# A four-layer decoder on one core per batch item: the last cross-attention scored by key, its slopes in bf16 parts, and the first stage, the hinge layer and the memory layer reordered

## The chip, the cores and the metric

The kernel runs on the 8 cores of one Trainium2 chip. Each core takes one batch item of 128 tokens by 128 features and computes the whole decoder for it; nothing passes between cores, and all weights are loaded by each core for itself. The metric is the device time in microseconds (us) of the slowest core; lower is better.

## The reference, cut to what matters

Four layers, each of self-attention, cross-attention with the context, and a feed-forward part, each with a layer norm ahead of it. The parts that the change touches:

```python
# L0 self-attention: heads of 8 mapped to latents of 32, rotary, causal softmax
q_lat = q @ q2l_w.T + q2l_b;  k_lat = k @ kv2l_w.T + kv2l_b;  v_lat = v @ kv2l_w.T + kv2l_b
q_lat = q_lat * cos + _rotate_half(q_lat) * sin
k_lat = k_lat * cos + _rotate_half(k_lat) * sin
q_for_k = q_lat @ wqk_w.T + wqk_b
att = softmax(where(causal, einsum('bhql,bhkl->bhqk', q_for_k, k_lat) * L ** (-0.5), -inf))
y = (att @ v_lat) @ l2o_w.T + l2o_b;  return y @ cproj_w.T + cproj_b
# L0 feed-forward: 64 hinge functions
s = einsum('btd,dm->btm', x, Win) + bin_
g = einsum('btmh,mh->btm', relu(s[..., None] * W1 + b1), W2) + b2
out = einsum('btm,md->btd', g, Wout) + bout
# L1 "attention": two cumulative memories, blended by a gate
blended = bw[..., 0:1] * pos_ret + bw[..., 1:2] * kv_ret
# L3 cross-attention, 16 heads of 8, with linear slopes
attn = einsum('bhqd,bhkd->bhqk', Q, K) * scale
bias = slopes[:, None, None] * (-abs(pos[None, :] - pos[:, None]))
out = softmax(attn + bias) @ V;  return out @ Wo + bo
```

## The kernel before, in words

Every engine has its program written out by hand: a list of stages, each with a function for VectorE (DVE), ScalarE (ACT), GpSimd (POOL) and TensorE (PE). An engine runs the functions of all stages one after the other, and the engines wait for each other through one counting semaphore each (`pe_done`, `act_done`, `vec_done`, `pool_done`). So what stands ahead of an instruction in its engine's list always runs first. Loads are issued at the start from SP's and ACT's queues, one per pack of weights (`C`, `Q`, `R`, ...), with one semaphore per pack.

Stages in order: L0a (`latent_stage`), L0x, L0f (`hinge_ffn`), L1a (`phase_memory`), L1x, L1f, L2a (a recurrence of 128 steps, some 74 us), L2x, L2f (experts), L3a, L3x, L3f. Each but L0a starts with layer norm statistics on DVE (`ln_vector`, L200: BN_STATS), two small activations on ACT (L217, L219), the normalised tile (L206) and its transposition on PE (`ln_tensor`, L242).

- **Fills.** `fill` (L230) issues matmuls of zeros, 128x512 in bf16, whose result nobody reads. They keep PE at work where it would wait. `FILLS` says how many stand at each place.
- **An attention by key** (L0a, L0x, L1x, L3a). PE scores four groups of four heads by query (L397: banks 0 to 3), from which DVE takes the lowest of each row (L491, four reductions; the scores are negated). PE scores the same again with keys on partitions (L406, banks `TURNED`). POOL splits the lowest values of groups 0 to 2 in two bf16 halves (L472, L474), DVE those of group 3; PE subtracts them by matmul (`shift`, L417). ACT takes the exponent of a whole bank at once (L460, four in all), and PE sums (L424) and weighs with the values (L432) with no transposition of the probabilities. The inverse of the sums is Ln and Exp on ACT (L499, L501), and the product on DVE (L506) goes into the last matmul (L896).
- **L3x before the change** is scored by query alone: the slopes are an f32 table that PE adds by identity matmuls (`fill_mask`, L265, L268), the exponent is taken head by head (L341, 16 activations with a sum each), and PE transposes the probabilities (L293, L299), DVE copies them out of PSUM (L350, L366), and PE weighs them (L307). The residual and the bias row go into the sum by matmul ahead of the query (`start_sum`, L248, L250).
- **L0a.** PE maps the 128 features of q and k to latents with block maps that come whole from pack `R` (`rope`, L718), twice each (plain and with halves swapped); DVE multiplies by the tables and adds biases (L659: `q_first`, `q_second`, `k_lat`, `k_swap`) and adds the k pair (L663). PE maps q by `wqk` (L762), adds causal masks to the four score banks (L387) and to the four turned banks (L391), and scores (L775 by query, L406 by key). The context is transposed ahead of the ropes (L747), and the values (L757) behind them.
- **L0f.** POOL shapes the hinge weights (L1001 to L1006) during L0x and L0f, then makes the key blocks of L1x (L593). PE sums residual (L248), bias row and the constant part of the hinges (L250) and the eight hinges (L1069).
- **L1a.** DVE multiplies `ret_cos` by `w_pos` (L1127) and waits for ACT's `root` (L1129) ahead of the last products (L1131 to L1134).

## Time and profile before

| what | value |
|---|---|
| median of 3 runs | 210.23 us (209.55 to 210.25) |
| the profiled execution: its own time | 210.12 us |
| its span on the slowest core (core 2) | 208.3 us; 1.8 us lie around it |
| spans of the 8 cores | 205.6 to 208.3 us |
| busy, share of the span | PE 93%, weight loads 49%, DVE 48%, ACT 40%, POOL 14% |
| matmuls, DVE, ACT, POOL instructions | 2492, 282, 295, 72 |
| moved by DMA | 9.24 MB |

How to read it: a timeline row has the start from the span's first instruction, the duration of the merged stretch, engine, line, operation, tiles, shapes, the count (x8) and, in brackets, how long the engine was idle before and who ended that. PE's rows count weight loads (PEld) apart; an f32 matmul shows as two passes. PE's busy time includes fills, so 93% does not mean that PE bounds the kernel. A stage lasts from the start of one L200 to the start of the next.

### The profile page before, as it was taken

What the parts mean: (1) busy time and instruction counts of PE and PEld (TensorE: products, weight loads), DVE (VectorE), ACT (ScalarE), POOL (GpSimd) and SP (SyncE); (2) the same over time, 40 slices, a digit from 0 to 9 for tenths busy, and PEclk for the clock granted to TensorE, in tenths of its full rate; (3) what the DMA queues carried; (4) which work ended last, traced back from release to release, by engine and by line L of the source; (5) the groups of instructions that cost most, each with busy time, mean ns of one, the idle gap of its engine ahead of it and who ended that gap; (6) DMA issues with size and microseconds to landing.
All of it is one profiled execution on the core that took longest, in us unless ns stands there. A gap on an engine that the chain in (4) does not pass through costs nothing.

```text
span 208.3 us, 5757 instructions; the slowest of 8 cores (205.6 to 208.3 us)
## 1 busy us (share of the span) xinstructions
PE 193.3 (93%) x2492; PEld 101.6 (49%) x2492; DVE 99.3 (48%) x282; ACT 83.3 (40%) x295; POOL 29.4 (14%) x72
## 2 busy tenths in 40 slices
PE   7999999999897899999999999999999998998973
PEld 2748666865483343333334333333574373854431
DVE  2167363647555733500704997000714955336654
ACT  3224525885145362333332333333555451519230
POOL 5002239069220001000001000000300000100000
PEclk9999999999999999999999999999999999999999
DMA  6992000499300000000000000000000000000000
GB/s 117 269 311 92 3 0 3 156 327 269 164 3 0 0 3 0 3 3 3 0 3 5 5 0 3 3 3 0 3 3 0 0 0 3 0 3 0 0 0 14
DMA packets 2191, 9.24 MB, mean 44 GB/s; under 512 B 243, under 2 KB 1267, under 8 KB 1779
## 3 DMA queue, kind: packets, MB, share of 16 engines
q1 hardware_dynamic: 1878, 8.55, 13.5%
q8 instruction: 19, 0.31, 0.7%
q10 hardware_dynamic: 288, 0.33, 0.6%
q14 instruction: 6, 0.05, 0.1%
HBM read 8.82 MB, written 0.07 MB: 43 GB/s over the span
## 4 chain that ended last, share of the span: by engine, by line
PE 80%; DVE 10%; ACT 3%; issue 3%; DMA 1%; POOL 1%; DVEq 0%; POOLq 0%
PE psum L236 16%; PE psum L1463 15%; PE psum L230 7%; PE psum L417 5%; PE psum L1700 3%; PE psum L424 2%; PE psum L397 2%; PE psum L406 2%; DMA residual<-in_x 1%; PE psum L265 1%; PE psum L1710 1%; PE psum L432 1%; PE psum L242 1%; DVE normed L206 1%; PE psum L1682 1%
## 5 line engine op out<-in xcount | busy, mean ns | idle before, releaser
L236 PE MATMUL psum<-zeros 128*32 128x320 bf16 x250 | 54.0, 297 | 0.0
L1442 ACT ACTIVATE scratch<-psum 128x1 f32<-128x1 f32 x128 | 21.9, 171 | 48.2 <-PE psum L1463 47.6
L1463 PEld LDWEIGHTS psum<-scratch,weights_L 128*32 128x32 f32 x1016 | 20.0, 108 | 43.2 <-ACT scratch L1442 42.5
L230 PE MATMUL psum<-zeros 128*128 128x512 bf16 x133 | 36.2, 399 | 1.0 <-DVE zeros L641 1.0
L1463 PE MATMUL psum<-scratch,weights_L 128*32 128x1 f32 x1016 | 30.8, 181 | 2.0
L230 PEld LDWEIGHTS psum<-zeros 128*128 128x128 bf16 x133 | 13.1, 104 | 15.0 <-issue 4.1
L460 ACT ACTIVATE probs<-psum 128x512 f32<-128x512 f32 x20 | 11.1, 598 | 19.0 <-PE psum L417 19.0
L186 ACT ACT_TABLE_LOAD x12 | 15.4, 1283 | 1.8 <-PEq L1985 1.6
L236 PEld LDWEIGHTS psum<-zeros 128*32 128x32 bf16 x250 | 15.5, 96 | 0.0
L491 DVE TENSOR_REDUCE lowest<-psum 128x4 f32<-128x512 f32 x20 | 12.5, 684 | 6.1 <-PE psum L397 4.1
L417 PE MATMUL psum<-minus,lowest 128*128 128x128 bf16 x160 | 11.1, 220 | 0.2 <-POOL lowest L474 0.2
L593 POOL TENSOR_TENSOR key_blocks_L<-keysT_L,weights_C 128x512 f32<-128x512 f32 x4 | 4.2, 1038 | 49.3 <-DVE keysT_L L580 29.6
L417 PEld LDWEIGHTS psum<-minus,lowest 128*128 128x128 bf16 x160 | 9.0, 98 | 2.1 <-POOL lowest L474 0.5
L217 ACT ACTIVATE log_var<-moments,ln_eps 128x1 f32<-128x1 f32 x11 | 3.2, 294 | 15.9 <-DVE moments L202 15.4
L472 POOL CAST lowest<-lowest 128x4 bf16<-128x4 f32 x15 | 2.8, 188 | 40.6 <-DVE lowest L491 39.4
L1700 PE MATMUL psum<-weights_M,normedT_padded 128*128 128x512 f32 x16 | 7.4, 604 | 0.0
L341 ACT ACTIVATE probs<-psum,lowest 128x128 f32<-128x128 f32 x16 | 5.6, 377 | 3.4 <-DVE lowest L355 3.4
L933 DVE COPY raw_qT<-psum 128x120 f32<-128x120 f32 x1 | 0.3, 282 | 13.3 <-PE psum L910 13.3
L424 PE MATMUL psum<-probs,sum_blocks 128*32 128x128 f32 x160 | 6.3, 276 | 0.0
L469 POOL TENSOR_SCALAR lowest<-lowest,rstd_wide 128x4 f32<-128x4 f32 x3 | 0.9, 298 | 35.4 <-DVE lowest L491 35.4
L206 DVE TENSOR_SCALAR normed<-psum,moments,rstd 128x128 f32<-128x128 f32 x9 | 3.7, 410 | 4.5 <-ACT rstd L219 4.5
L200 DVE BATCH_NORM_STATS2 stats<-psum 128x6 f32<-128x128 f32 x9 | 2.7, 300 | 6.1 <-PE psum L896 2.3
(412 smaller groups left out, 290.0 us busy)
## 6 DMA issues: line engine op xcount, KB each, us to landing
weights_L<-in_L SPq DMA_DIRECT2D x1, 2369.0 KB, 11.4
weights_M<-in_M SPq DMA_DIRECT2D x1, 2248.0 KB, 18.6
weights_X<-in_X SPq DMA_DIRECT2D x1, 1153.0 KB, 12.8
weights_L<-in_L SPq DMA_DIRECT2D x1, 613.0 KB, 9.7
weights_X<-in_X SPq DMA_DIRECT2D x1, 527.0 KB, 8.0
weights_L<-in_L SPq DMA_DIRECT2D x1, 448.0 KB, 13.1
weights_R<-in_R SPq DMA_DIRECT2D x1, 256.0 KB, 5.8
weights_V<-in_V SPq DMA_DIRECT2D x1, 224.0 KB, 6.4
```

What stands on the lines that cost most here:

```text
L186: act.preload_act_table_set(name)
L206: vec.tensor_scalar(normed[:], source, moments[:, 0:1], rstd[:], ALU.subtract, ALU.mult).then_inc(vec_done, V.step(f"{s}.xn"))
L230: pe.matmul(target, zeros16[:], over_slots(zeros16[:])[:, 0:target.shape[-1] // T], start=True, stop=True)
L236: pe.matmul(psum[32 * j:32 * j + 32, n, 0:5 * 64], zeros16[:, 0:32], zeros16[:, 0:64].unsqueeze(1).broadcast_to([128, 5, 64]), start=True, ...
L341: last = act.activation(probs[:, g, j], score_bank(g, j), ACT.Exp, bias=lowest[:, h:h + 1], scale=-1.0, accum_out=sums[:, h:h + 1])
L417: last = pe.matmul(scores_of(g)[:, j], lowest16[:, part, h:h + 1].broadcast_to([128, T]), minus16[:], start=False, stop=part == 1, skip_gr ...
L424: last = pe.matmul(psum[LAT * j:LAT * j + LAT, 2, 0:128], sum_blocks[:, LAT * g:LAT * g + LAT], probs[:, g, j], start=g == 0, stop=g == RO ...
L460: act.activation(probs[:, g].rearrange("p j k -> p (j k)"), bank(TURNED[g]), ACT.Exp, scale=-1.0).then_inc(act_done, A.step(f"{s}.exp{g}"))
L491: vec.tensor_reduce(lowest[:, SLOTS * g:SLOTS * g + SLOTS], slots(bank(g)), AXIS_X, ALU.min).then_inc(vec_done, V.step(f"{s}.lowest{g}"))
L1442: act.activation(states[:, t:t + 1], bank(2)[:, t:t + 1], ACT.Tanh).then_inc(state_made, 1)
L1463: last = pe.matmul(psum[32 * j:32 * j + 32, 2, t:t + 1], W("L2", "wh", 32 * j, 32), states[:, t - 1:t], start=False, stop=True, skip_group ...
L1700: pe.matmul(hidden_bank(e), normedT, W("M2", "experts", e * 2 * EH, 2 * EH), start=False, stop=True).then_inc(pe_done, P.step(f"{s}.hidden ...
```

## The change

1. **L3x by key.** The by-query softmax and its helpers are gone, and L3x runs like the other attentions. The slopes are three bf16 parts (the second and third for even heads alone, as those of odd heads are powers of two), added by matmuls with the bf16 identity (`alibi_parts`, L267 and L270 of the changed kernel): two parts to each by-query bank ahead of the transposition, and three to the turned banks at four places. The output bias is added to the residual on POOL, and the residual goes into the sum behind the weighing.
2. **L0a.** `Q` is loaded from SP's queue and `C` from ACT's; `R` shrinks from 256 KB to 131 KB and is the third load of SP's queue instead of the fourth; the context comes behind `V0`. The block maps are built on POOL from 32-column maps (two new products, in `scratch[8]`). PE does k ahead of q, moves one bias product ahead and the context's transposition behind the masks, the values ahead of the k ropes; two turned masks stand behind the scores by query and two directly ahead of their shifts.
3. **L0x and L0f.** The constant part of the hinges is a matmul in L0x with a copy on ACT, 1 fill instead of 7 ahead of L0x's transposition; POOL adds `bout` to it and the whole to the residual, and L0f's sum waits for that instead of adding two products.
4. **L1a.** `ret_cos * w_pos` goes from DVE to ACT; the wait for `root` moves behind the products of the key sums. One fill more ahead of the transposition and one behind.

What stands on PE in L3x, from the last matmul of L3a to the last of L3x; before:

```order
L896 MATMUL psum<-weights_L,resultT 128x128
L268 MATMUL psum<-weights_L,weights_C 128x256 x2
L265 MATMUL psum<-weights_L,weights_C 128x512
L242 MATMUL psum<-weights_C,normed 128x128
L248 MATMUL psum<-residual,weights_C 128x128
L250 MATMUL psum<-rows,ones 128x128
L862 MATMUL psum<-normedT_padded,weights_L 128x128
L265 MATMUL psum<-weights_L,weights_C 128x512
L277 MATMUL psum<-key_blocks_L,qT 128x256 x2
L280 MATMUL psum<-key_blocks_L,qT 128x512
L265 MATMUL psum<-weights_L,weights_C 128x512
L280 MATMUL psum<-key_blocks_L,qT 128x512 x2
```

and now, from the transposition on (10 matmuls of L267 and L270 like those below stand ahead of it):

```order
L243 MATMUL psum<-weights_C,normed 128x128
L770 MATMUL psum<-normedT_padded,weights_L 128x128
L267 MATMUL psum<-weights_L,ident 128x512
L270 MATMUL psum<-weights_L,ident 128x2x128 x2
L277 MATMUL psum<-key_blocks_L,qT 128x512 x4
L267 MATMUL psum<-weights_L,ident 128x512
L270 MATMUL psum<-weights_L,ident 128x2x128 x2
L286 MATMUL psum<-qT,key_blocks_L 128x128 x16
L302 MATMUL psum<-minus,lowest 128x128 x24
L267 MATMUL psum<-weights_L,ident 128x512
L270 MATMUL psum<-weights_L,ident 128x2x128 x2
L302 MATMUL psum<-minus,lowest 128x128 x8
```

The residual's sum no longer stands between transposition and query, the transpositions of probabilities are gone, and one group of slopes stands ahead of the last eight shifts.

PE in L0a around the scores, before:

```order
L762 MATMUL psum<-scratch,weights_V 64x512 x2
L387 MATMUL psum<-causal,ident 128x512 x3
L391 MATMUL psum<-ident,causal 128x512 x4
L387 MATMUL psum<-causal,ident 128x512
L775 MATMUL psum<-scratch 128x128 x16
L406 MATMUL psum<-scratch 128x128 x16
L443 MATMUL psum<-residual,weights_C 128x128
L417 MATMUL psum<-minus,lowest 128x128 x32
```

and now:

```order
L675 MATMUL psum<-scratch,weights_V 64x512 x2
L258 MATMUL psum<-causal,ident 128x512 x3
L682 MATMUL psum<-weights_C,context 128x128
L258 MATMUL psum<-causal,ident 128x512
L689 MATMUL psum<-scratch 128x128 x16
L262 MATMUL psum<-ident,causal 128x512 x2
L286 MATMUL psum<-scratch 128x128 x16
L328 MATMUL psum<-residual,weights_C 128x128
L302 MATMUL psum<-minus,lowest 128x128 x16
L293 MATMUL psum<-ident,causal 128x512
L302 MATMUL psum<-minus,lowest 128x128 x8
L293 MATMUL psum<-ident,causal 128x512
```

Four masks that stood ahead of the scores (L391) stand behind them now (L262, L293); the context's transposition stands ahead.

POOL from the end of L0x to the start of L1a, the piece that L0f's sum waits for now:

```order
L907 TENSOR_SCALAR small<-weights_X 128x8
L910 TENSOR_TENSOR small<-small,weights_X 128x8
L912 TENSOR_SCALAR scratch<-weights_X 128x128 x8
L957 TENSOR_TENSOR scratch<-scratch,weights_X 128x128
L478 TENSOR_TENSOR key_blocks_L<-keysT_L,weights_R 128x512
L962 TENSOR_TENSOR residual<-residual,scratch 128x128
L1098 TENSOR_TENSOR residual<-residual,normed 128x128
```

L957 and L962 are new, on either side of the key blocks that stood there before.

The diff, cut to its core:

```diff
-    "U": [("lat_k", 128), ("l2o", ROUNDS * LAT), ("wv", D), ("v_b", 1)],
-    "R": [("q_first", 128), ("q_second", 128), ("k_lat", 128), ("k_swap", 128)],
-    "L0": [("both", T), ("cos", T), ("sin", T)],
+    "U": [("lat_k", 128), ("l2o", LAT), ("wv", D), ("v_b", 1)],
+    "R": [("q_maps", 2 * LAT), ("k_maps", 2 * LAT), ("slot", SLOTS), ("less", 2), ("both", T)],
+    "L0": [("cos", T), ("sin", T)],
...
-FILLS = dict(turned=1, ropes=2, recurrence=3, rstd=1, scaled=1, start=9, norm=7, lines=3, mask=3, q=2, score0=0, score1=0, score2=0, turn0=0, turn1=0,
-             weigh0=2, turn2=0, weigh1=0, turn3=2, step=2, experts=4, logits=1, memory=2, waves=6,
+FILLS = dict(turned=2, ropes=3, recurrence=3, behind=1, rstd=1, scaled=1, start=8, norm=7, lines=3, mask=3, q=2, score0=0, score1=0, score2=0, turn0=0, turn1=0,
+             weigh0=2, turn2=0, weigh1=0, turn3=2, step=2, experts=4, logits=1, memory=3, memory_turned=1, waves=6,
...
+        def alibi_parts(pe, n, g, parts, first=True):
+            tile = W("L3", "alibi").bitcast(BF16)
+            pe.matmul(bank(n), ident16[:], tile[:, g * FF:g * FF + FF], start=first, stop=False, skip_group_check=True)
+            for part in range(1, parts):
+                at = ROUNDS * FF + ((part - 1) * ROUNDS + g) * FF // 2
+                pe.matmul(slots(bank(n))[:, 0:SLOTS:2], ident16[:],
+                          tile[:, at:at + FF // 2].rearrange("p (j k) -> p j k", j=SLOTS // 2), start=False, stop=False,
                           skip_group_check=True)
...
+                if g in late_alibi:
+                    alibi_parts(pe, turned[g], g, ALIBI_PARTS, False)
+                if late_mask is not None and g not in masked:
+                    pe.matmul(bank(TURNED[g]), late_mask[:], over_slots(ident16[:]), start=False, stop=False,
+                              skip_group_check=True)
...
-                act.dma_start(weights["Q"][:], packs["Q"]).then_inc(loaded["Q"], 16)
+                act.dma_start(weights["C"][:], packs["C"]).then_inc(loaded["C"], 16)
...
+                pool.wait_ge(loaded["R"], 16)
+                pool.tensor_tensor(
+                    head_maps[:, 0:256].rearrange("p (j m l) -> p j m l", j=SLOTS, m=2),
+                    W("R", "q_maps").rearrange("p (m l) -> p m l", m=2).unsqueeze(1).broadcast_to([128, SLOTS, 2, LAT]),
+                    slot_mask.unsqueeze(2).unsqueeze(3).broadcast_to([128, SLOTS, 2, LAT]), ALU.mult).then_inc(
+                    pool_done, G.step(f"{s}.q_maps"))
+                pool.tensor_tensor(
+                    head_maps[:, 256:512].rearrange("p (m j l) -> p m j l", j=SLOTS, m=2),
+                    W("R", "k_maps").rearrange("p (m l) -> p m l", m=2).unsqueeze(2).broadcast_to([128, 2, SLOTS, LAT]),
+                    slot_mask.unsqueeze(1).unsqueeze(3).broadcast_to([128, 2, SLOTS, LAT]), ALU.mult).then_inc(
+                    pool_done, G.step(f"{s}.k_maps"))
...
-                by_key_turned_masks(pe, causal16, range(ROUNDS))
+                pe.wait_ge(loaded["ctx"], 16)
+                pe.transpose(context_bank, context[:], ident).then_inc(pe_done, P.step("contextT"))
...
+                by_key_turned_masks(pe, causal16, (0, 1))
+                pe.wait_ge(act_done, A.after("contextT"))
...
+                if alibi:
+                    pe.wait_ge(loaded["L3"], 16)
+                    for g in range(ROUNDS):
+                        alibi_parts(pe, g, g, 2)
+                    alibi_parts(pe, turned[0], 0, ALIBI_PARTS)
...
+                pool.wait_ge(act_done, A.after("L0x.hinge_bias"))
+                pool.tensor_tensor(hinge_bias, hinge_bias, W("X0", "bout"), ALU.add).then_inc(
+                    pool_done, G.step(f"{s}.bias"))
                 ahead_pool(pool, vec_done, V, "L1", s)
+                pool.wait_ge(act_done, A.after(f"{s}.residual"))
+                pool.wait_ge(pool_done, G.after(f"{s}.bias"))
+                pool.tensor_tensor(residual[:], residual[:], hinge_bias, ALU.add).then_inc(pool_done, G.step(f"{s}.residual"))
...
-                start_sum(pe, s, n, "hinge", [(W("X0", "b2", part=slice(0, M)).broadcast_to([M, T]),
-                                               W("X0", "wout", part=slice(0, M)))])
+                start_sum(pe, s, n, bias_added=True)
...
-                vec.wait_ge(vec_done, V.after(f"{s}.w_pos"))
-                ts(ret_cos, ret_cos, w_pos, None, ALU.mult).then_inc(vec_done, V.step(f"{s}.pos"))
-                vec.wait_ge(act_done, A.after(f"{s}.root"))
-                chain(tt(w_kv, w_kv, root, ALU.mult), "w_kv_root")
...
+                act.wait_ge(vec_done, V.after(f"{s}.w_pos"))
+                act.activation(ret_cos, ret_cos, ACT.Copy, scale=w_pos).then_inc(act_done, A.step(f"{s}.pos"))
...
                 sync.dma_start(residual[:], x_dram).then_inc(loaded["x"], 16)
-                sync.dma_start(weights["C"][:], packs["C"]).then_inc(loaded["C"], 16)
-                sync.dma_start(context[:], ctx_dram).then_inc(loaded["ctx"], 16)
+                sync.dma_start(weights["Q"][:], packs["Q"]).then_inc(loaded["Q"], 16)
                 sync.dma_start(weights["R"][:], packs["R"]).then_inc(loaded["R"], 16)
                 sync.dma_start(weights["L0"][:], packs["L0"]).then_inc(loaded["L0"], 16)
                 sync.dma_start(weights["V0"][:], packs["V0"]).then_inc(loaded["V0"], 16)
+                sync.dma_start(context[:], ctx_dram).then_inc(loaded["ctx"], 16)
```

## Rows read from the trace of the kernel before

**Rows 1.** The cores' spans and mean granted TensorE clock

```profile
core 1: 206.5 us, clock 0.991
core 2: 208.3 us, clock 0.999
core 5: 205.7 us, clock 1.000
```

**Rows 2.** The page, part 4: the chain that ended last, by engine

```profile
PE 80%; DVE 10%; ACT 3%; issue 3%; DMA 1%; POOL 1%; DVEq 0%; POOLq 0%
```

**Rows 3.** The timeline of core 2: starts of stages, L0a to L3f

```profile
3.86 0.29 DVE L200 BATCH_NORM_STATS2 stats<-residual 128x6 f32<-128x128 f32 x1 [2.64 <-DMA residual<-in_x]
...
23.25 0.30 DVE L200 BATCH_NORM_STATS2 stats<-psum 128x6 f32<-128x128 f32 x1 [0.58 <-PE psum L788]
...
34.80 0.30 DVE L200 BATCH_NORM_STATS2 stats<-psum 128x6 f32<-128x128 f32 x1 [0.58 <-PE psum L896]
...
53.52 0.30 DVE L200 BATCH_NORM_STATS2 stats<-psum 128x6 f32<-128x128 f32 x1 [0.58 <-PE psum L1251]
...
64.38 0.30 DVE L200 BATCH_NORM_STATS2 stats<-psum 128x6 f32<-128x128 f32 x1 [0.58 <-PE psum L896]
...
182.46 0.30 DVE L200 BATCH_NORM_STATS2 stats<-psum 128x6 f32<-128x128 f32 x1 [0.58 <-PE psum L896]
...
196.36 0.30 DVE L200 BATCH_NORM_STATS2 stats<-psum 128x6 f32<-128x128 f32 x1 [0.58 <-PE psum L896]
```

**Rows 4.** The timeline of core 2: L1x towards its sums, L3x's normalised tile

```profile
60.65 0.16 DVE L474 TENSOR_TENSOR lowest<-lowest 128x4 bf16<-128x4 f32 x1
...
61.42 0.43 PE L424 MATMUL psum<-probs,sum_blocks 128*32 128x128 f32 x8
...
183.57 0.41 DVE L206 TENSOR_SCALAR normed<-psum,moments,rstd 128x128 f32<-128x128 f32 x1 [0.60 <-ACT rstd L219]
```

**Rows 5.** The timeline of core 2: L0x up to its transposition

```profile
24.01 1.69 PE L230 MATMUL psum<-zeros 128*128 128x512 bf16 x7
...
25.53 0.27 PE L242 MATMUL psum<-weights_C,normed 128*128 128x128 f32 x1
```

**Rows 6.** The timeline of core 2: POOL in L0x and L0f, L0f's sum

```profile
25.22 0.41 POOL L481 TENSOR_TENSOR residual<-residual,weights_X 128x128 f32<-128x128 f32 x1 [0.19 <-ACT residual L225]
...
31.28 4.66 POOL L1006 TENSOR_SCALAR scratch<-weights_X 128x128 f32<-128x128 f32 x8
...
35.91 1.03 POOL L593 TENSOR_TENSOR key_blocks_L<-keysT_L,weights_C 128x512 f32<-128x512 f32 x1
...
37.19 0.27 ACT L225 COPY residual<-psum 128x128 f32<-128x128 f32 x1
...
37.64 0.39 PE L248 MATMUL psum<-residual,weights_C 128*128 128x128 f32 x2
...
38.78 2.05 PE L1069 MATMUL psum<-scratch 128*128 128x128 f32 x16
```

**Rows 7.** The timeline of core 2: L1a around the key sums

```profile
48.59 0.39 PE L1242 MATMUL psum<-scratch,weights_L 128*128 128x128 f32 x2
...
48.63 0.68 DVE L1127 TENSOR_SCALAR scratch<-scratch,small 128x128 f32<-128x128 f32 x1
...
49.42 0.29 DVE L1131 TENSOR_TENSOR scratch<-psum,scratch 128x128 f32<-128x128 f32 x1
```

**Rows 8.** The timeline of core 2: L0a, the turned k and the scores

```profile
14.13 0.69 DVE L663 TENSOR_TENSOR scratch<-scratch 128x512 f32<-128x512 f32 x1
...
15.61 1.17 PE L775 MATMUL psum<-scratch 32*128 32x128 f32 x32
...
20.29 0.42 PE L424 MATMUL psum<-probs,sum_blocks 128*32 128x128 f32 x8
```

**Rows 9.** The timeline of core 2: the fills at the start

```profile
0.97 4.02 PE L230 MATMUL psum<-zeros 128*128 128x512 bf16 x9 [0.97 <-DVE zeros L641]
```

**Rows 10.** Core 1, one stretch: busy PE, PEld, DVE, ACT, POOL; clock, DMA, GB/s

```profile
8.10:11.45 3.35, 3.35 (x38) 2.27 (x34) 1.79 (x3) 0.47 (x2) 0.45 (x1) 0.50 0.95 304
```

More of the change, by code:

```diff
@@ L39 @@
 MEANS_AT = 24
+ALIBI_PARTS = 3
 SUM_IN_FIRST_BANK = (0, 1, 4)
@@ L250, in start_sum @@
                 pe.matmul(out_bank(n), lhsT, rhs, start=False, stop=False)
-        def score_bank(g, j):
-            return slots(bank(5 if g == 0 and j >= SLOTS // 2 else g))[:, j]
-        PAIRS = [slice(0, SLOTS // 2), slice(SLOTS // 2, SLOTS)]
-        def pair_bank(half):
-            return slots(bank((0, 5)[half]))[:, PAIRS[half]]
-        def fill_mask(pe, g, lhsT, tile):
-            if g:
-                pe.matmul(bank(g), lhsT, tile, start=True, stop=False)
-            else:
-                for half in range(2):
-                    pe.matmul(pair_bank(half), lhsT, tile[:, PAIRS[half]], start=True, stop=False)
@@ L270, in softmax_tensor_scores @@
-        def softmax_tensor_scores(pe, s, keys, key_ready, filled, between=lambda g: None):
-            for g in range(ROUNDS):
-                if g == 0:
-                    key_ready(pe)
-                part = slice(LAT * g, LAT * g + LAT)
-                if g == 0:
-                    for half in range(2):
-                        pe.matmul(pair_bank(half), qT[part], keys[part, PAIRS[half]], start=not filled,
-                                  stop=True).then_inc(pe_done, P.step(f"{s}.scores0" + "ab"[half]))
-                else:
-                    pe.matmul(bank(g), qT[part], keys[part].rearrange("p j k -> p (j k)"), start=not filled,
-                              stop=True).then_inc(pe_done, P.step(f"{s}.scores{g}"))
-                between(g)
-                if g < ROUNDS - 1:
-                    fill(pe, bank(4), FILLS[f"score{g}"])
@@ L331, in softmax_scalar @@
-        def softmax_scalar(act, s, before=lambda g: None):
-            for g in range(ROUNDS):
-                before(g)
-                if g:
-                    act.wait_ge(vec_done, V.after(f"{s}.lowest{g}"))
-                for j in range(SLOTS):
-                    h = SLOTS * g + j
-                    if g == 0 and j % 2 == 0:
-                        act.wait_ge(vec_done, V.after(f"{s}.lowest0" + "ab"[j // 2]))
-                    last = act.activation(probs[:, g, j], score_bank(g, j), ACT.Exp, bias=lowest[:, h:h + 1],
-                                          scale=-1.0, accum_out=sums[:, h:h + 1])
-                    if g == ROUNDS - 1 and j == 1:
-                        last.then_inc(act_done, A.step(f"{s}.exp{g}a"))
-                last.then_inc(act_done, A.step(f"{s}.exp{g}"))
@@ L894, in tensor @@
-                fill(pe, bank(3 if alibi is None else 0), FILLS["result"])
+                pe.wait_ge(act_done, A.after(f"{s}.residual"))
+                if mask is not None:
+                    by_key_turned_masks(pe, mask, (2,))
+                pe.wait_ge(vec_done, V.after(f"{s}.q"))
+                if mask is not None:
+                    by_key_turned_masks(pe, mask, (1,))
+                key_ready(pe)
+                by_query_tensor(pe, s, keys, alibi or mask is not None)
+                if alibi:
+                    alibi_parts(pe, turned[2], 2, ALIBI_PARTS)
@@ new lines, in tensor @@
+                if mask is not None:
+                    by_key_turned_masks(pe, mask, (0, 3))
+                by_key_tensor(pe, s, lambda g, j: qT[LAT * g:LAT * g + LAT],
+                              lambda g, j: keys[LAT * g:LAT * g + LAT, j], table, range(ROUNDS) if mask is not None else (0, 1, 2) if alibi else (),
+                              n if o_b and not alibi else None, turned=turned,
+                              late_alibi=(3,) if alibi else ())
+                if alibi or not o_b:
+                    start_sum(pe, s, n, bias_row, bias_added=bool(o_b))
@@ L1826, in _pad, with _bf16_parts @@
     return np.concatenate([a, np.zeros((rows - a.shape[0], a.shape[1]), a.dtype)])
+def _bf16_parts(a, parts):
+    rest, out = a.astype(np.float32), []
+    for _ in range(parts):
+        bits = rest.view(np.uint32)
+        high = (bits + 0x7FFF + ((bits >> 16) & 1)) & np.uint32(0xFFFF0000)
+        out.append((high >> 16).astype(np.uint16))
+        rest = rest - high.view(np.float32)
+    rests = [x.reshape(T, H, T) for x in out[1:]]
+    assert not any(x[:, 1::2].any() for x in rests), "slopes of odd heads are powers of two"
+    out = out[:1] + [x[:, 0::2].reshape(T, -1) for x in rests]
+    return np.ascontiguousarray(np.concatenate(out, axis=1)).view(np.float32)
 def _stack(a):
```

272 lines of the change are left out of this document (99 added, 173 removed).

## The prediction

> **What bounds the kernel now.** I read first the cores' spans, since the slowest of eight is the metric: core 2 needs 208.3 us, core 5 only 205.7 [rows 1]. Then the chain of waits: PE has 80% of it [rows 2], but fills stand in that, so PE is named also where it only covers a wait. So I cut the timeline into stages by their first statistics [rows 3] and asked in each that the change touches what ends last. L3x lasts 196.36 − 182.46 = 13.90 us, L1x, an attention by key with its keys and bias ready, 64.38 − 53.52 = 10.86, L0x 34.80 − 23.25 = 11.55. L0a ends at 23.25, 19.39 after its first statistics at 3.86. These stages hang on waits between engines, not on throughput, and the change edits those waits. The sum is made against the profiled execution, 210.12 us (span 208.3 and 1.8 around it), 0.11 below the median of 210.23. What a measurement here can tell from no change is about 0.5%, 1.05 us.
>
> **L3x by key.** I take L1x as the pattern. From its statistics to its first matmul of sums pass 61.42 − 53.52 = 7.90 us, from there to the next statistics 64.38 − 61.42 = 2.96 [rows 3, 4]. The slopes come on top. A bf16 pass of 512 columns takes (1.69 − 0.38)/6, about 0.22 us, from seven fills in 1.69 with a last one of about 0.38 [rows 5]; a half pass I estimate at 0.11, so a full set of three parts (one whole, two halves) at 0.44. They stand in four places:
> - Ahead of the transposition: four whole with four halves, and one set, 4 × 0.33 + 0.44 = 1.76 us. The normalised tile is done at 183.57 + 0.41 = 183.98, 1.52 after the statistics began [rows 3, 4], and PE comes free some 0.2 before them. So they end just about when the tile is ready: 0 taken, at most 0.2.
> - Behind the query: one set where L1x has two fills: 0.
> - Behind the scores by query: one set, in the place of the residual's sum of L1x, which goes behind the weighing and lies beside the logarithm on ACT: 0.
> - Ahead of the last eight shifts: one set. In L1x DVE's last split ends at 60.65 + 0.16 = 60.81 and the sums start 0.61 later [rows 4], so PE goes from shift to shift and has no hole there. Full 0.44, at least 0.
>
> The other engines have no more to do than in L1x: POOL adds a bias to the residual and splits three groups, ACT has four exponents in place of sixteen. So 7.90 + 0.44 + 2.96 = 11.30, a gain of **2.60**. The bounds are 3.0 (the last set hidden) and 1.9 (half passes as dear as whole ones at the end, 0.88 for the set, and 0.2 late at the start).
>
> **L0x.** The seven fills from 24.01 on hold the transposition back to 25.53 [rows 5]. Now there stand a product of two f32 passes, some 0.38 as of the three such pairs of L0f between 37.64 and 38.78 [rows 6], and one fill of 0.22: PE is free at 24.61. L0x's tile is ready, by the same distance to the statistics as in L3x, at 23.25 + 1.52 = 24.77, so the transposition can start at 24.82. Gain **0.70**. That is what L0x is longer than L1x, too: 0.69. Bounds 0.5 and 0.7. The cover lost: ACT's copy of that product stands between the values and the sums of weights, and the query's scores wait for it, but they come over 1 us later.
>
> **L0f.** Four f32 passes leave the stretch between the residual's sum at 37.64 and the hinges at 38.78 [rows 6], 1.14 us or 0.38 a pair; the pair of the residual stays. New is a wait for POOL. POOL ends the hinge weights at 31.28 + 4.66 = 35.94; then 0.41 for the bias, as the add at 25.22, and 1.03 for the key blocks, to 37.38; ACT's copy of the residual ends at 37.19 + 0.27 = 37.46. The add ends at 37.46 + 0.41 = 37.87, and the sum starts as far behind it as now behind the copy, 0.18, at 38.05. The hinges start at 38.05 + 0.38 = 38.43, and the first ones are ready by then. Gain 38.78 − 38.43 = **0.35**. Bounds 0 (POOL late by as much) and 0.76 (no wait at all).
>
> **L1a.** DVE's product that goes to ACT takes 0.68 and ends at 48.63 + 0.68 = 49.31; the key sums end on PE at 48.59 + 0.39 = 48.98, and DVE takes them at 49.42 [rows 7]. Without it, it can take them at 49.02, 0.40 earlier; the product with the root, a column alone, moves between two of them, and I take 0.02 for it. Gain **0.38**, bounds 0.1 (ACT's copy late) and 0.44 (with PE's end). One more fill ahead of the transposition ends with the tile: 0.
>
> **L0a.** The scores start at 15.61 though k was turned at 14.13 + 0.69 = 14.82 [rows 8]: PE does four turned masks and the last straight one between. Now the scores follow k: 0.75 earlier. The ropes of q lose the context's transposition ahead of them and gain a fill, and k's products no longer wait for the copy of the values: 0.2. The input's 64 KB share the engines with C's 64 KB, no longer with Q's 132 KB: 0.2 of the 3.86. Behind the scores PE pays the masks back: four of 0.22 are 0.88 on the way to the sums, now 20.29 − 15.61 = 4.68; some 0.3 of it (an estimate) falls into the holes in which PE waits for DVE's lowest values between the shifts. So 0.56 goes back. Gain 0.75 + 0.2 + 0.2 − 0.56, about **0.6**. POOL's two map products, a quarter and a half of one of 1.03 each [rows 6], follow R's landing; R has 125 KB less and stands one place ahead, so I count them as hidden ahead of the ropes. Bounds −1.0 and +2.0, as core 5 ends 2.6 before core 2 with the same program [rows 1].
>
> A word of the Trainium skill speaks against the 0.2 of the input: "DMA: Bandwidth & Descriptors", section "Issuing engines are not separate DMA queues", says that loads issued by several engines run on the same sixteen and interleave. By that rule an exchange between SP's and ACT's queues brings the input nothing but its smaller neighbour, and without the 0.2 the sum would be 205.7. No row here shows the input alone.
>
> **The sum.** 2.60 + 0.70 + 0.35 + 0.38 + 0.6 = 4.63; 210.12 − 4.63 = **205.5 us**.
>
> **The rivals.**
> - *The clock settles the first stage otherwise.* The nine fills at the start take 4.02 us, 0.45 each [rows 9], twice the 0.22 of later, so PE starts at 1.2 GHz; core 1 fell back to it for all of 8.10 to 11.45 (granted clock 0.50) [rows 10]. Core 2 is 2.6 us behind core 5. With the first stage rearranged no core may be as late as core 2: half of the 2.6 more, 204.2. Chance 0.18. The Trainium skill, "TensorE: Matmul & The Clock Gate", section "What's actually happening", says that the throttled state is the default and activity releases it; by that the fill taken from the start speaks against this rival, and the fill added behind it for it.
> - *The small terms do not come.* The maps on POOL hold the ropes, and POOL the sum of L0f: L0a 0 and L0f 0, 206.4. Against it stands POOL's room in [rows 6]. Chance 0.20.
> - *L3x gives half.* The slopes ahead of the transposition are late and the late set is paid twice: 1.5 in place of 2.60, 206.6. Chance 0.08.
> - *Slower.* In L0x, L0f and L1a six fills and four passes leave PE, and it falls back to 1.2 GHz there and stays. Core 1 shows the price: one stretch of 3.35 at 0.50 and a span 0.8 above core 5's [rows 1, 10]. That is 0.24 a us; to lose 4.63 + 1.05 PE would have to stay low for over 24 us, and with 25, from L0x into L1a, it gives 211.5. Against it: the fills of L1a stay, and the mean clock of all three cores is 0.99 or more. Chance 0.04.
>
> **How the numbers follow.** Forecast 205.5 with 0.50 (205.0 to 206.0 by its small bounds). The range takes in the clock's 204.2 below and the two weaker cases above, 206.4 and 206.6: 203.9 to 206.9; what is left out is the slower case and the tails. Faster by over 0.5% are the forecast, three rivals but for a tail: 0.93. Within 0.5%: 0.04. Slower: 0.03.
>
> **What would show it.** In the changed profile L3x lasts 11.3 us, its sums start 8.3 after the statistics, and the last slopes stand between the third and the last shifts. L0x lasts 10.9, L0f 5.7; in L1a DVE takes the key sums within 0.1 of their end. In L0a the scores start with the end of the turned k. I am wrong if L3x lasts over 12, if PE waits for POOL ahead of the ropes, or if a core shows a granted clock of 0.50 behind 20 us.

## The result and the profile after

The changed kernel takes **206.91 us** (median of 4 runs, 206.39 to 207.88) against 210.24 of the kernel before (4 runs), a ratio of 0.985 with a 95% interval of 0.981 to 0.990. The forecast was 205.5, from 203.9 to 206.9: the sign is right, the gain is 3.3 us where 4.7 was wanted from the median, and the median stands 0.01 outside the range. Two steps took what is missing, L0a with the cores that stay at a low clock, and L1a. The profiled run took 207.14 us with a span of 205.3.

The cores' spans and mean granted clock of the changed kernel (to read against [rows 1]):

```profile
core 0: 205.3 us, clock 0.997
...
core 6: 203.4 us, clock 0.991
core 7: 201.6 us, clock 0.997
```

Cores 0 to 5 end at 204.9 to 205.3, core 7 at 201.6: the spread has grown from 2.7 to 3.7 us. The starts of stages on core 0 (timeline, DVE; they answer to [rows 3]; the row at 50.27 is the second norm of L1a, which stood at 50.65 on core 2 before):

```profile
2.83 0.29 DVE L201 BATCH_NORM_STATS2 stats<-residual 128x6 f32<-128x128 f32 x1 [1.60 <-DMA residual<-in_x]
...
23.88 0.30 DVE L201 BATCH_NORM_STATS2 stats<-psum 128x6 f32<-128x128 f32 x1 [0.58 <-PE psum L704]
...
34.78 0.30 DVE L201 BATCH_NORM_STATS2 stats<-psum 128x6 f32<-128x128 f32 x1 [0.58 <-PE psum L802]
...
40.49 0.30 DVE L201 BATCH_NORM_STATS2 stats<-psum 128x6 f32<-128x128 f32 x1 [0.60 <-PE psum L980]
...
50.27 0.29 DVE L1046 BATCH_NORM_STATS2 stats<-scratch 128x6 f32<-128x128 f32 x1
...
182.05 0.30 DVE L201 BATCH_NORM_STATS2 stats<-psum 128x6 f32<-128x128 f32 x1 [0.58 <-PE psum L802]
...
193.33 0.30 DVE L201 BATCH_NORM_STATS2 stats<-psum 128x6 f32<-128x128 f32 x1 [0.58 <-PE psum L802]
```

| stage | before, core 2 | after, core 0 | forecast of the step | measured |
|---|---|---|---|---|
| up to L0x's statistics | 23.25 | 23.88 | −0.6 | **+0.63** |
| L0x | 11.55 | 10.90 | −0.70 | −0.65 |
| L0f | 6.07 | 5.71 | −0.35 | −0.36 |
| L1a to its second statistics | 9.78 | 9.78 | −0.38 | **0.00** |
| L3x | 13.90 | 11.28 | −2.60 | −2.62 |
| span | 208.33 | 205.31 | −4.63 | −3.02 |

Three of five steps came within 0.05 us. In L0x, L0f and L3x, on core 0 (timeline):

```profile
24.64 0.48 PE L1653 MATMUL psum<-weights_X 64*128 64x128 f32 x2
...
25.05 0.39 PE L231 MATMUL psum<-zeros 128*128 128x512 bf16 x1
...
25.46 0.33 PE L243 MATMUL psum<-weights_C,normed 128*128 128x128 f32 x1
...
37.51 0.45 POOL L962 TENSOR_TENSOR residual<-residual,scratch 128x128 f32<-128x128 f32 x1 [0.21 <-ACT residual L226]
...
38.02 0.49 PE L251 MATMUL psum<-residual,weights_C 128*128 128x128 f32 x2 [0.23 <-POOL residual L962]
...
38.43 2.02 PE L980 MATMUL psum<-scratch 128*128 128x128 f32 x16
...
183.64 0.33 PE L243 MATMUL psum<-weights_C,normed 128*128 128x128 f32 x1
...
189.40 0.38 PE L267 MATMUL psum<-weights_L,ident 128*128 128x512 bf16 x1
...
190.37 0.42 PE L309 MATMUL psum<-probs,sum_blocks 128*32 128x128 f32 x8
```

L0x's transposition starts 1.58 after the statistics, when the tile is ready; L0f's sum waits for POOL's add, 3.24 after its statistics, as the sum of the prediction had it (38.05 − 34.80 = 3.25); L3x's sums start 8.32 after its statistics (8.34 foretold), the late slopes at 189.40 ahead of the last shifts.

**L1a.** DVE and POOL, then ACT at the stage's start, on core 0 (timeline; three answers):

```profile
48.71 0.29 DVE L1038 TENSOR_TENSOR scratch<-psum,scratch 128x128 f32<-128x128 f32 x1 [0.29 <-PE psum L1156]
...
49.12 0.52 DVE L1041 TENSOR_TENSOR small<-small 128x1 f32<-128x1 f32 x1
49.56 0.28 DVE L1043 TENSOR_TENSOR scratch<-scratch 128x128 f32<-128x128 f32 x1
...
49.02 1.93 POOL L435 TENSOR_SCALAR scratch<-scratch 128x512 f32<-128x512 f32 x1
...
39.83 1.28 ACT L187 ACT_TABLE_LOAD   x1
...
41.13 0.29 ACT L218 ACTIVATE log_var<-moments,ln_eps 128x1 f32<-128x1 f32 x1
```

DVE takes the key sums 48.71 − 40.49 = 8.22 after the statistics, before 49.42 − 40.87 = 8.55 [rows 7]: the gain of the step came, 0.33. Then the product with the root, a column, takes 0.52 (before, 0.15 at 49.23) and gives it all back. The other 0.05 of the forecast went at the start: L0f is shorter now, but ACT's table load still ends at 41.11, and the logarithm starts 0.64 after the statistics instead of 0.55.

**L0a.** PE and DVE on core 0, and the same lines on core 7 (timelines):

```profile
6.08 0.63 PE L636 MATMUL psum<-weights_U 128*128 128x32 f32 x2 [1.21 <-DMA weights_U<-in_U]
...
9.47 1.24 PE L626 MATMUL psum<-scratch 32*128 32x128 f32 x16
...
13.15 1.08 PE L675 MATMUL psum<-scratch,weights_V 128*64 128x512 f32 x4
...
14.80 0.69 DVE L553 TENSOR_TENSOR scratch<-scratch 128x512 f32<-128x512 f32 x1
...
15.54 1.17 PE L689 MATMUL psum<-scratch 32*128 32x128 f32 x32
...
20.93 0.43 PE L309 MATMUL psum<-probs,sum_blocks 128*32 128x128 f32 x8
```

```profile
4.61 0.47 PE L636 MATMUL psum<-weights_U 128*128 128x32 f32 x2
...
7.22 0.73 PE L626 MATMUL psum<-scratch 32*128 32x128 f32 x16
...
11.84 1.17 PE L689 MATMUL psum<-scratch 32*128 32x128 f32 x32
...
17.22 0.43 PE L309 MATMUL psum<-probs,sum_blocks 128*32 128x128 f32 x8
```

The ropes of q take 1.24 on core 0 and 0.73 on core 7, so core 0 is at 1.2 GHz there; the map at 13.15 is back at the pitch of 2.4 (1.08). PE stood still for 1.21 ahead of it all, for U, which landed 4.9 us after its issue (before, 4.2, with 192.5 KB against 144.5). The scores follow the turned k at once on both, 0.05 behind 14.80 + 0.69 = 15.49, and the sums come 5.38 later, before 4.68 [rows 8].

**Late cores.** Each execution tells the span of all 8 cores, so the runs hold far more than a median. I call a core late that ends over 2 us behind the earliest core of its kernel. Left out of these counts are core executions with a granted clock of about 0.96 for the whole run, which struck all kernels on one chip alike. Before: 63 of 316 late, the others at 205.85 in the mean, the late ones at 208.04. Changed kernel: 43 of 70 late, the others at 201.87, the late ones at 204.83. The metric is the slowest of eight, so one late core decides it, before as after.

Two kinds are counted together there, and the core's mean granted clock tells them apart. In every profiled run the late cores above 0.9935 show no low stretch and ran PE slowly from the start, as core 0 here; by that mark they are 36 of the 63 before, 34 of the 43 now. The late cores below it, 27 and 9, show a stretch at 0.50, as core 1 does in [rows 10]. The cut at 2 us passes through the second kind: at 1.5 us 96 of 316 would be late before, at 2.6 us 48, and of the changed kernel 45 and 39 of 70. So the first kind is the cleaner sign: 36 of 316 before, 34 of 70 now. The runs were taken on several chips, on which the kernel before had between 11 of 88 and 19 of 68 late.

### The profile page after: what moved, and what is told of

Read it like the earlier page. It is cut to its first block, busy times and chain, and to the rows that moved or that the text cites. A ratio compares the mean times of both kernels' runs of the same rounds, so it can differ in the third digit from the quotient of the medians.

```text
span 205.3 us, 5903 instructions; the slowest of 8 cores (201.6 to 205.3 us)
## 1 busy us (share of the span) xinstructions
PE 190.0 (93%) x2574; PEld 101.7 (50%) x2574; DVE 95.8 (47%) x274; ACT 81.3 (40%) x272; POOL 32.9 (16%) x83
## 3 DMA queue, kind: packets, MB, share of 16 engines
q1 hardware_dynamic: 1878, 8.55, 13.9%
## 4 chain that ended last, share of the span: by engine, by line
PE 79%; DVE 9%; ACT 4%; issue 4%; DMA 2%; POOL 1%; ACTq 0%; DVEq 0%; POOLq 0%
PE psum L237 17%; PE psum L1377 15%; PE psum L231 7%; PE psum L302 5%; PE psum L1614 3%; PE psum L309 3%; PE psum L277 3%; PE psum L286 2%; DMA weights_U<-in_U 2%; PE psum L317 2%; PE psum L1624 1%; PE psum L626 1%; PE psum L1596 1%; PE psum L770 1%; PE psum L980 1%
## 5 line engine op out<-in xcount | busy, mean ns | idle before, releaser
L231 PE MATMUL psum<-zeros 128*128 128x512 bf16 (+1 forms) x126 | 34.5, 401 | 1.0 <-DVE zeros L530 1.0
L345 ACT ACTIVATE probs<-psum 128x512 f32<-128x512 f32 x24 | 13.3, 598 | 23.0 <-PE psum L302 22.9
L231 PEld LDWEIGHTS psum<-zeros 128*128 128x128 bf16 x126 | 12.5, 105 | 13.7 <-issue 3.2
L376 DVE TENSOR_REDUCE lowest<-psum 128x4 f32<-128x512 f32 x24 | 15.0, 682 | 6.6 <-PE psum L277 5.3
L302 PE MATMUL psum<-minus,lowest 128*128 128x128 bf16 x192 | 13.2, 220 | 0.2 <-POOL lowest L359 0.2
L478 POOL TENSOR_TENSOR key_blocks_L<-keysT_L,weights_R 128x512 f32<-128x512 f32 x4 | 4.2, 1038 | 49.9 <-DVE keysT_L L465 29.6
L302 PEld LDWEIGHTS psum<-minus,lowest 128*128 128x128 bf16 x192 | 11.1, 98 | 2.0 <-POOL lowest L359 0.5
L357 POOL CAST lowest<-lowest 128x4 bf16<-128x4 f32 x18 | 3.4, 187 | 43.9 <-DVE lowest L376 42.4
L309 PE MATMUL psum<-probs,sum_blocks 128*32 128x128 f32 x192 | 7.6, 276 | 0.0
L391 DVE TENSOR_TENSOR resultT<-psum,inversesT 128x128 f32<-128x128 f32 x5 | 1.5, 292 | 13.0 <-PE psum L317 13.0
## 6 DMA issues: line engine op xcount, KB each, us to landing
weights_U<-in_U ACTq DMA_DIRECT2D x1, 144.5 KB, 4.9
```

The source lines that it names most:

```text
L231: pe.matmul(target, zeros16[:], over_slots(zeros16[:])[:, 0:target.shape[-1] // T], start=True, stop=True)
L302: last = pe.matmul(scores_of(g)[:, j], lowest16[:, part, h:h + 1].broadcast_to([128, T]), minus16[:], start=False, stop=part == 1, skip_gr ...
L309: last = pe.matmul(psum[LAT * j:LAT * j + LAT, 2, 0:128], sum_blocks[:, LAT * g:LAT * g + LAT], probs[:, g, j], start=g == 0, stop=g == RO ...
L345: act.activation(probs[:, g].rearrange("p j k -> p (j k)"), bank(turned[g]), ACT.Exp, scale=-1.0).then_inc(act_done, A.step(f"{s}.exp{g}"))
L376: vec.tensor_reduce(lowest[:, SLOTS * g:SLOTS * g + SLOTS], slots(bank(g)), AXIS_X, ALU.min).then_inc(vec_done, V.step(f"{s}.lowest{g}"))
L478: pool.tensor_tensor(key_blocks[pack][:], over_slots(keysT[pack][:]), slot_mask.unsqueeze(2).broadcast_to([128, SLOTS, T]), ALU.mult).then ...
```

## The experiments

All are edits of the changed kernel. Theory A: PE's idle stretch ahead of U keeps its clock low. Theory B: it is the ninth fill, taken from the start. Theory C: DVE's column product in L1a is slow because POOL works beside it. Theory D: late cores are more frequent now and dearer.

**Is the share of late cores real?** The changed kernel again, unedited.

> The changed kernel once more, for the share of cores that end late. So far 20 of its 32 core executions ended over 2 us behind the earliest, against 18 of 88 of the kernel before, and one late core of eight is enough for a late time. Theory D (late cores are more frequent in the changed kernel, and cost 2.7 us there against 2.2 before): 20 to 30 of 48 late again, nearly every execution has one, median 206.4 to 207.2. Rival (20 of 32 was chance): about 10 of 48.

23 of 38 late; the four runs in which all cores count took 206.67 to 207.97, median 207.8. The 20 of 32 was no chance; theory D holds.

**The ninth fill alone.**

```diff
-FILLS = dict(... start=8 ...)
+FILLS = dict(... start=9 ...)
```

> The changed kernel with the ninth fill given back at the start. In the changed kernel six of eight cores run PE at 1.2 GHz until 13.1 to 13.5 us, and on them PE is idle for 0.44 to 1.21 us between the first transposition and the landing of U (5.4 to 6.05). Theory A (that idle stretch keeps the clock low): the ninth fill ends at 4.99 in place of 4.57 and only holds the transposition 0.4 later, the idle time stays at 0.1 to 0.8, several cores stay late; the slowest core within 0.6 of the changed kernel's, 206.3 to 207.5. Theory B (the ninth fill itself is what the clock misses): at most one or two of eight cores are low until 13, L0a lasts 17.2 to 18.3 on the others, about 204.6.

13 of 48 late, 206.78. In count it goes the way of B, but five of six runs still had a late core, and the time hardly moved.

**The same fills, ahead of the wait for U.**

```diff
                 ln_tensor(pe, s, 0)
+                fill(pe, bank(7), FILLS["turned"])
                 pe.wait_ge(loaded["U"], 16)
...
-                fill(pe, bank(7), FILLS["turned"])
```

> The changed kernel with its two fills behind the first products of U moved ahead of the wait for U, so that PE does no more in all. Theory A (the idle stretch ahead of U keeps the clock low): no core has PE idle for over 0.4 us between 1 and 7 us, the granted clock rises to 1.00 by 6.6 on most cores and L0a lasts 17.3 to 18.5 there; about 204.7. Theory B (the missing ninth fill): nothing is changed, six of eight cores low until 13, 206.9.

10 of 48 late, 206.38: no more work for PE, a third of the share of late cores. The ninth fill is not the only thing that counts, so B alone falls. But core 3 of the profiled run had no idle stretch above 0.2 us there and was late all the same, so A in its plain form is weakened too.

**Q and C exchanged back.**

```diff
-                act.dma_start(weights["C"][:], packs["C"]).then_inc(loaded["C"], 16)
+                act.dma_start(weights["Q"][:], packs["Q"]).then_inc(loaded["Q"], 16)
...
-                sync.dma_start(weights["Q"][:], packs["Q"]).then_inc(loaded["Q"], 16)
+                sync.dma_start(weights["C"][:], packs["C"]).then_inc(loaded["C"], 16)
```

> The changed kernel with Q and C exchanged back: Q ahead of U on ACT's queue, C behind the input on SP's. Theory A with the order of loads as the cause of the late U: the input lands at 3.1 to 3.9 and U at 4.1 to 5.5 as in the kernel before, PE idles 0.5 at most, most cores rise by 6.6 us; about 205.2, the input's 0.3 given back. Rival (U's landing has nothing to do with the order): U at 5.4 to 6.05 as now, six of eight late, 206.9 to 207.2.

19 of 48 late, 206.47. U lands at 4.3 to 5.4, and late cores stay, though fewer. Neither side got its number. L0a's statistics start at 3.22 in the mean of the cores, against 3.02 in the ten profiled runs that load in the changed order (2.92 to 3.15) and 3.49 before: the exchange of Q and C is worth some 0.2 to the input.

**U first, nothing else** (U ahead of Q on ACT's queue, C on SP's).

> The changed kernel with nothing but the order of loads edited: U first on ACT's queue, Q behind it, C on SP's behind the input. Theory A (PE idle until U lands keeps the clock low): U lands at 3.3 to 4.0, the products of U stand right behind the transposition, and late cores become rare with no fill added, under 10 of 48, median 204.5 to 206.4. Rival (it is the amount of PE's work that counts, and U's landing only shifts it): 15 or more of 48 late as with Q and C exchanged (19 of 48), 206.5.

14 of 32 late, 206.55. U lands at 3.2 to 3.9. PE on core 0, which was late (timeline):

```profile
4.68 0.45 PE L243 MATMUL psum<-weights_C,normed 128*128 128x128 f32 x1
4.92 0.47 PE L636 MATMUL psum<-weights_U 128*128 128x32 f32 x2
5.38 0.28 PE L641 MATMUL psum<-weights_Q,weights_U 128*32 128x1 f32 x8
5.60 1.04 PE L231 MATMUL psum<-zeros 128*128 128x512 bf16 x2
...
8.21 1.24 PE L626 MATMUL psum<-scratch 32*128 32x128 f32 x16
...
11.91 1.98 PE L675 MATMUL psum<-scratch,weights_V 128*64 128x512 f32 x4
```

No wait for U is left, and the ropes still take 1.24. **Theory A falls** as the whole cause: a core stays slow without any wait for U. Whether 14 of 32 is fewer than 43 of 70 is not settled by so few.

**Fewer fills.** `turned=0` in place of 2.

> The changed kernel with the two fills behind U's first products taken away, the opposite direction. If what PE does between 1 and 8 us sets the clock, late cores are at least as many as in the changed kernel (20 of 32 and 23 of 38): 30 or more of 48, the early cores end no later or up to 0.4 earlier, median 206.6 to 207.8. Rival (fills there do nothing for the clock, their place ahead of U did): 20 to 30 of 48 late.

33 of 40 late, 206.59. The count speaks against the rival, but 11 of the 33 are cores with a low stretch: in the profiled run cores 5 to 7 fell to 0.50 between 7 and 14 us, and in the two profiled runs of the changed kernel none did there. Slow from the start were 22 of 40, hardly more than 34 of 70. So fills behind U's products seem to keep a core up more than to make it rise. What stands is a wider theory, which these runs support and do not prove: PE's work in the first microseconds counts, its amount and its place, and the idle wait for U is one of several stretches that lack it.

**L1a: POOL held back.**

```diff
+                if pack == "X1" and i == 1:
+                    engine.wait_ge(vec_done, V.after("L1a.blended"))
```

> The changed kernel with POOL's second rounding of the ternary weights held back (one wait more on POOL, ahead of L435) until the blended tile of L1a is made, so that POOL is idle during the product with the root (L1041, 128x1, 0.52 us with POOL's L435 beside it). Theory C (that product is slow because POOL works beside it): it takes 0.15 as L1129 did, the second statistics of L1a come 9.4 to 9.5 us after the first in place of 9.78. Rival (it is slow in itself, or waits for ACT): 0.52 and 9.78 stay.

DVE and POOL on core 0 (timeline):

```profile
45.81 0.15 DVE L1043 TENSOR_TENSOR small<-small 128x1 f32<-128x1 f32 x1
45.92 0.29 DVE L1045 TENSOR_TENSOR scratch<-scratch 128x128 f32<-128x128 f32 x1
...
46.76 1.93 POOL L437 TENSOR_SCALAR scratch<-scratch 128x512 f32<-128x512 f32 x1 [1.12 <-DVE scratch L1047]
```

The product takes 0.15, the second statistics come 9.47 after the first on every core. Theory C holds: 0.31 of the missing 0.38.

**Several at once**: ninth fill, fills ahead of U, L1a's product on ACT, and each group of slopes of L3x one place earlier.

```diff
+                act.activation(w_kv, w_kv, ACT.Copy, scale=root).then_inc(act_done, A.step(f"{s}.w_kv_root"))
...
+                if alibi:
+                    alibi_parts(pe, turned[1], 1, ALIBI_PARTS)
                 pe.wait_ge(vec_done, V.after(f"{s}.xnT"))
                 pe.matmul(q_bank, q, normedT, start=True, stop=True).then_inc(pe_done, P.step(f"{s}.q"))
                 if alibi:
-                    alibi_parts(pe, turned[1], 1, ALIBI_PARTS)
+                    pe.wait_ge(act_done, A.after(f"{s}.residual"))
+                    alibi_parts(pe, turned[2], 2, ALIBI_PARTS)
...
-                              late_alibi=(3,) if alibi else ())
+                              late_alibi=())
```

> The changed kernel with the ninth fill back, its two fills moved ahead of the wait for U, the product with the root in L1a on ACT (a column scaled by a column) and in L3x each group of slopes one place earlier: group 1 between transposition and query, 2 behind the query, 3 behind the scores by query, none ahead of the last shifts. Theory C: L1a's second statistics come at 9.45 in place of 9.78. On L3x: the late set of slopes costs its 0.44, so the stage falls from 11.28 to 10.85 as L1x; rival: the sets placed earlier push query or scores by as much, 11.2 or more. Clock: by the shares of either half alone (13 and 10 of 48), 4 to 8 of 48 core executions late; early cores at 201.0 in the mean; time 203.2 where no core is late, 205.9 where one is.

None of 28 late, on the chip where the changed kernel had 23 of 38; the only run in which all cores count took 204.11. L3x lasts 10.85. On core 5, with statistics at 179.10 and 189.96 (timeline):

```profile
181.06 0.38 PE L270 MATMUL psum<-weights_L,ident 128*128 128x256 bf16 x2
...
181.40 0.49 PE L772 MATMUL psum<-normedT_padded,weights_L 128*128 128x128 f32 x2
...
187.00 0.43 PE L309 MATMUL psum<-probs,sum_blocks 128*32 128x128 f32 x8
```

The set stands in the hole between transposition and query, and the sums start 7.90 after the statistics, as in L1x [rows 3, 4]. The late set's price was its full 0.43. L1a missed: 9.72 in place of 9.45. The stall went to the next product that DVE takes from SBUF alone, at the same POOL instruction (core 1, timeline):

```profile
45.69 1.93 POOL L435 TENSOR_SCALAR scratch<-scratch 128x512 f32<-128x512 f32 x1
...
45.91 0.54 DVE L1044 TENSOR_TENSOR scratch<-scratch 128x128 f32<-128x128 f32 x1
```

**Three fills ahead of U**, with POOL held back in L1a instead.

> As the kernel before in this call, but with three fills ahead of the wait for U (and one behind its products), and in L1a the product with the root left on DVE and POOL's second rounding held back in its place. If more work for PE ahead of U makes late cores rarer, fewer than 5 of 48 are late, and the median is 203.3; if the number of fills no longer matters, as many as in that kernel. L1a 9.47, L3x 10.85.

1 of 32 late; two runs in which all cores count, 203.94 and 204.82. L1a 9.47, L3x 10.85. L0a took 17.72 in the mean of the eight cores of the profiled run, 17.32 in the kernel before this one: two fills more (three ahead of U and one behind, in place of two ahead) cost 0.40.

**Three turned masks back ahead of the scores.**

> The changed kernel with three of the four turned masks of L0a back ahead of the scores (the fourth shares its bank with the context). My sum had the scores 0.75 earlier by the late masks, 0.56 given back. If that step was right, on the early cores the scores start 0.6 later after the turned k than now, and the stretch from scores to sums falls from 5.38 to about 4.9, so that the stage is 0.1 to 0.2 longer. Rival (the give-back is all of it): the stage is as long as now or shorter.

PE on core 3, an early one (timeline; the k was turned at 11.23 + 0.69 = 11.92):

```profile
12.59 1.17 PE L690 MATMUL psum<-scratch 32*128 32x128 f32 x32
...
17.31 0.43 PE L309 MATMUL psum<-probs,sum_blocks 128*32 128x128 f32 x8
```

Scores 0.67 behind k instead of 0.05, sums 4.72 later instead of 5.38: 5.39 against 5.43. Core 7, the other early one, has the same 0.67 and 4.72. The rival is right: late masks bring 0.04 or nothing.

**The best parts together**: ninth fill, two fills ahead of U, POOL held back, slopes earlier.

> The changed kernel with the ninth fill, its two fills ahead of the wait for U, POOL's second rounding of L1a held back, and each group of slopes of L3x one place earlier. Stages: L1a 9.47, L3x 10.85, the others as in the changed kernel, so an early core ends 0.31 + 0.43 = 0.74 before an early one there (201.9 in the mean), at 201.2. Theory A widened (PE kept at work until U lands is what makes the clock rise early): no or almost no undisturbed core is late, time 203.3 to 204.5. Rival: a fifth of the cores late as with one half alone, time about 206.

204.23 (203.34 to 206.78), ratio to the kernel before 0.975, 0.969 to 0.980 (worked out without the run of 206.78, which had two late cores); 4 of 48 late, early cores at 201.20. That is nearer to the widened theory than to the rival, but three of six runs had a late core.

**The same with U first.**

> As x_best, with U first on ACT's queue and Q behind it, C on SP's behind the input. If U's landing at 5.0 to 6.0 is what the first products wait for, U now lands by 4.5 and C by 4.8; the products of U then stand behind the transposition without a wait, the bias of q comes 0.3 to 0.5 earlier on early cores, and the stage is that much shorter, 16.9 to 17.2. Rival: Q, now last of the four, takes U's place (5.3 or later) and the stage stays at 17.3 to 17.6 or is longer, as the transposition waits for C.

**203.70 us** (203.31 to 204.65), ratio 0.973, 0.969 to 0.977; 1 of 48 late. L0a takes 17.13 in the mean (17.41 on the early cores of the run before), but the input lands 0.2 to 0.3 later, so early cores end where they did, 201.25. The gain is in the worst run. 1 of 48 against 4 of 48 is too few to rank the two; both beat the kernel before and the changed one.

## Why the prediction was right and wrong

- **L3x, L0x, L0f: right**, each within 0.05 us. L1x as the pattern plus one late set gave 11.30, measured 11.28; moving that set took exactly it away. The new wait for POOL in L0f cost what the sum had.
- **L1a: the step failed at "a column alone ... I take 0.02 for it".** The key sums were taken earlier as foretold, but the column's product now falls just behind the start of POOL's L435 and takes 0.52. Before, it stood at 49.23, between the end of POOL's L547 and 49.32, when L550 began, and took 0.15; the product ahead of it had paid in its place, 0.68, ending 0.08 behind L547. The lines before, on core 2 (timeline):

```profile
48.54 0.69 POOL L547 TENSOR_SCALAR scratch<-weights_X,weight_inverses 128x512 f32<-128x512 f32 x1
...
49.23 0.15 DVE L1129 TENSOR_TENSOR small<-small 128x1 f32<-128x1 f32 x1
49.32 1.93 POOL L550 TENSOR_SCALAR scratch<-scratch 128x512 f32<-128x512 f32 x1
```

  The row of 0.68 [rows 7] was the warning: the prediction took it as the price of that instruction and not of its neighbour. The Trainium skill, "SBUF — State Buffer", section "SBUF: two separate sides", says that DVE with two inputs in SBUF and GpSimd share a port pair as an exclusive lock, and the loser blocks for the whole instruction. The trace agrees that such a product is held (0.52 and 0.54, 0.15 with POOL idle), but not to the end: L1041 is done at 49.64, L435 at 50.95, and L1043, with two inputs in SBUF as well, takes 0.28 in its midst.
- **L0a failed: −0.6 forecast, +0.63 on the slowest core, some −0.4 on early ones** (they reach L0x at 20.2 and 20.5, before at 20.5 to 21.0). Three terms of its sum were off.
  - The masks: the scores came 0.7 earlier, but 0.70 went back and not 0.56. The "holes" of 0.3 that should have taken masks in are not there.
  - The 0.2 at the ropes did not come: k was turned 9.0 to 9.2 after the statistics on cores 7 and 6, 8.6 to 8.9 on early cores before. Two things that the sum put at nothing bear on it. U came later, at 5.47 in the mean of eight cores against 5.04, and core 6 waits 0.45 for it; with U first and nothing else the three early cores took 16.9 to 17.4 for L0a, against 17.4 and 17.6. And POOL's map for q, counted as hidden, ends at 7.12 on core 7, where the ropes start at 7.22; on core 1 of the kernel run again PE waits 0.19 for it, which is one of the signs of being wrong that the prediction named.
  - The input came 0.34 earlier in the mean of eight cores (3.15, before 3.49), more than the 0.2; the exchange is worth about that 0.2 by the run with Q and C exchanged back, and what brought the rest is not shown. The rule of the Trainium skill that stands beside that step is not tested by it, as the exchange also gave the input the smaller neighbour. What early cores gained up to L0x is no more than the input's share.
- **The clock: the rival had the right mechanism and the wrong sign.** I gave 0.18 to no core being as late as core 2, at 204.2, and none to more cores being late. The share rose from a fifth to three fifths, and a late core loses 204.83 − 201.87 = 2.96 now, 2.19 before. That is not only the mixture of the two kinds: those slow from the start lose 205.01 − 201.87 = 3.14 now and 208.32 − 205.85 = 2.47 before. What makes them dearer is shown in part: core 0 has 7.5 us of PE's work at the low clock from L0a's transposition to the map, where core 2 before had 6.8, and waits 1.21 for U besides. The wait is not needed for the price, as late cores lose 2.89 with U first as well. That dearer late core is what the metric sees: early cores gained 205.85 − 201.87 = 3.98, late ones 208.04 − 204.83 = 3.21, and the median 3.33. So of the 4.63 some 0.65 went in L1a and in L0a's terms, and 0.77 to the late core's higher price. The share itself cost little, since 28 of the 34 runs before in which all cores count had a late core as well (at one in five a core, 1 − 0.8⁸ = 0.83). "Core 2 is 2.6 us behind core 5" was read as one core's bad luck; with eight cores it is the usual case.
- **A sign of being wrong showed beyond L0a, too.** The prediction named a granted clock of 0.50 behind 20 us, and core 6 of the profiled run fell to it in L2f (windows: PE, PEld, DVE, ACT, POOL, clock, DMA, GB/s):

```profile
155.70:157.40 1.70, 1.70 (x3) 0.68 (x2) 1.11 (x6) 0.41 (x3) 0.00 (x0) 0.50 0.00 0
```

  L2f takes 16.26 there and 14.70 on core 0, and that made core 6 late, at 203.4, though it rose early in L0a. It was not the slowest core; one core of the kernel with three fills ahead of U did the same. Whether the change brought it is not shown.
- What stays open: which of PE's instructions count for the clock. The shares order the kernels by what PE does between the first fills and the ropes (33 of 40 late with two fills less, 43 of 70 in the changed kernel, 10 of 48 with the two moved ahead of U, 4 of 76 with the ninth back as well), but no run separates work from its kind, and why one core rises and another does not in the same run stays open.

## What to carry to other kernels

When the metric is the slowest of several cores, read the spans of all cores of all runs as a distribution: a change that cuts the share of late cores to a third shows little in the median (206.4 against 206.9 here) until hardly any is left. When an instruction is far dearer than the same form elsewhere, its price may belong to the engine beside it, and whatever is put in its place may pay it, as the 0.52 and 0.54 of L1a did. A stage built like another one is best priced by that one's rows plus what comes on top.

## What the hardware showed unexpectedly

A PE that is at 1.2 GHz from the first instruction has no low stretch in the granted clock: core 0 shows a mean of 0.997 though its ropes at 9.47 run at half speed, as core 2 before showed 0.999 [rows 1] with all its ropes in 2.09, where core 5 took 1.47. The durations of equal instructions tell (1.24 against 0.73). A core that rose and fell back does show its stretch (0.50 on core 6 above). The same program rises at different times on different cores and runs; the Trainium skill, "TensorE: Matmul & The Clock Gate", section "What's actually happening", says that it varies from run to run how many of the first matmuls are slow. The runs here agree: the same program had from 3 to 7 late cores of 8 in the runs of the changed kernel in which all cores count.
